# Attention and expert layer on one core: another order of TensorE's products inside a sequence, and the first norm's statistics on ScalarE

### What is the reference?

```python
def reference(x, ctx, Wq, bq, Wk, bk, Wv, bv, Wo, bo, router, gating, up, down):
    q, k, v = heads(_layernorm(x) @ Wq + bq), heads(ctx @ Wk + bk), heads(ctx @ Wv + bv)
    attn = softmax(einsum('bhqd,bhkd->bhqk', q, k) / sqrt(16))
    x = x + merge(einsum('bhqk,bhkd->bhqd', attn, v)) @ Wo + bo
    h = _layernorm(x)
    w, e = top_k(softmax(h @ router), 2)          # two experts for each token
    y = (silu(h @ gating[E]) * (h @ up[E])) @ down[E]
    return x + sum_over_chosen(softmax(w) * y)
```

### Which lines change?

On TensorE the order inside a sequence becomes: scores, values (at b = 3 a queries product), projection, keys or queries (at b = 3 the values), swap of the maxima, attention product, swapped scores. Before it was: scores, projection, values, attention product, swap of the maxima, keys or queries, swapped scores. Values and keys or queries now share one bank, and the projection has the other.

The statistics of the first norm, from group 2 on, move from VectorE's two bn_stats steps to ScalarE, as four sums at b = 3 and four squares of the centred x at b = 0 of the next group. With them the reciprocal deviation is made one group later, at the end of b = 0, and stored and repeated at b = 1 instead of b = 0. On VectorE three pieces of the routing move ahead of the subtraction of the maxima, and the scaling of the transposed x goes behind keep_raw. ScalarE's squares of x1 are spread in another way. The diff is cut; what is left out are names of banks, waits and the first two sequences.

```diff
@@ sync engine, stage_a @@
-                    if b == 0 and nxt and g > 0:
+                    if b == 1 and nxt and g > 0:
                         store_rstd(g + 1)
...
                     if b == 0 and nxt and g > 0:
+                        load_xT(g + 1)
+                    if b == 1 and nxt and g > 0:
                         repeat_rstd(g + 1)
-                        load_xT(g + 1)
...
                     if b == 2 and far:
-                        wait(sp, s_ln, (g + 2) * LN_STEPS)
+                        if g == 0:
+                            wait(sp, s_ln, 2 * LN_STEPS)
+                        else:
+                            wait(sp, s_x_stat, g * 8)
                         wait(sp, s_xbo, g + 2)
                         load_x(g + 2)
@@ GpSimd, stage_a @@
-                    if b == 3 and far:
-                        root(g + 2)
+                    if b == 0 and prev and nxt:
+                        root(g + 1)
@@ TensorE, stage_a @@
                     wait(pe, s_exp, i * 3 - 2)
-                    if two:
-                        project(i - 2, other_bank(i, 0))
-                    wait(pe, s_exp, i * 3 - 1)
...
                     if b < 3:
-                        values(u, b + 1, other_bank(i, 1))
+                        values(u, b + 1, other_bank(i, 0))
                     elif nxt:
-                        queries(g + 1, 1, other_bank(i, 1))
-                    if one:
-                        attend(i - 1, other_bank(i, 2))
+                        queries(g + 1, 1, other_bank(i, 0))
+                    wait(pe, s_exp, i * 3 - 1)
+                    if two:
+                        project(i - 2, other_bank(i, 1))
+                    if nxt and b < 3:
+                        wait(pe, s_vc, i + 2)
+                        if b < 2:
+                            keys(g + 1, 1 - u, b, other_bank(i, 0))
+                        else:
+                            queries(g + 1, 0, other_bank(i, 0))
+                    if nxt and b == 3:
+                        wait(pe, s_piece_c, min(5 + i, SEQS))
+                        values(1 - u, 0, other_bank(i, 0))
+                    wait(pe, s_exp, i * 3)
                     if b == 3 and prev2 and nxt:
                         places(g - 2, other_bank(i, 3)[:, 2 * P:3 * P])
                     swap_max(i, other_bank(i, 3))
...
-                    if nxt and b < 3:
-                        wait(pe, s_vc, i + 2)
-                        if b < 2:
-                            keys(g + 1, 1 - u, b, other_bank(i, 1))
-                        else:
-                            queries(g + 1, 0, other_bank(i, 1))
-                    if nxt and b == 3:
-                        wait(pe, s_piece_c, min(5 + i, SEQS))
-                        values(1 - u, 0, other_bank(i, 1))
...
-                    if b == 1 and nxt:
-                        wait(pe, s_turn, i)
-                        route_logits(g + 1, other_bank(i, 2))
+                    if b == 1 and nxt and g > 0:
+                        wait(pe, s_x1, i - 1)
+                        route_logits(g + 1, other_bank(i, 1))
...
+                    if one:
+                        attend(i - 1, other_bank(i, 2))
+                    if i == 1:
+                        wait(pe, s_turn, i)
+                        route_logits(1, other_bank(i, 2))
                     scores_swapped(i)
@@ ScalarE: new functions, and stage_a @@
+            def sum_x(g, b):
+                if b == 0:
+                    wait(act, s_x, g * 16 + 16)
+                    wait(act, s_ln, 2 * LN_STEPS)
+                    wait(act, s_square, (g - 2) * GROUP)
+                wait(act, s_x_stat, (g - 2) * 8 + b)
+                nc.scalar.activation(squares[:], x_sb[:, b, :], ACT.Identity, accum_out=stats[:, b, 0:1]).then_inc(s_x_stat, 1)
+
+            def square_x(g, b):
+                if b == 0:
+                    wait(act, s_ln, g * LN_STEPS)
+                    wait(act, s_square, (g - 2) * GROUP + 1)
+                wait(act, s_x_stat, (g - 2) * 8 + GROUP + b)
+                nc.scalar.activation(squares[:], x_sb[:, b, :], ACT.Square, bias=stats[:, b, 0:1], scale=-float(D),
+                                     accum_out=stats[:, b, 1:2]).then_inc(s_x_stat, 1)
...
                     if nxt and b == 3:
-                        copy_piece(g + 1, 1 - u, 3, other_bank(i, 1))
+                        copy_piece(g + 1, 1 - u, 3, other_bank(i, 0))
+                    if b == 3 and far:
+                        sum_x(g + 2, 0)
+                        sum_x(g + 2, 1)
                     if b == 2 and prev:
                         second_norm(g - 1, (0, 1))
                     if b < 3:
-                        copy_values(i + 1, other_bank(i, 1))
-                    if b == 3 and core:
-                        square_x1(i - 3)
+                        copy_values(i + 1, other_bank(i, 0))
+                    if b == 0 and prev and nxt:
+                        for k in range(GROUP):
+                            square_x(g + 1, k)
...
-                    if two and b != 2:
+                    if b == 1 and prev:
+                        square_x1(i - 3)
                         square_x1(i - 2)
...
+                    if b == 3 and far:
+                        sum_x(g + 2, 2)
+                        sum_x(g + 2, 3)
+                    if b == 3 or b == 0 and prev:
+                        square_x1(i - 3)
@@ VectorE: new function, and stage_a @@
+            def first_eps_summed(g):
+                wait(dve, s_x_stat, (g - 1) * 8)
+                wait(dve, s_rstd, g)
+                nc.vector.tensor_scalar(var_eps[:], stats[:, :, 1], float(D) ** -3, EPS, ALU.mult, ALU.add).then_inc(s_ln, LN_STEPS)
...
                     row_maxes(i)
-                    if b == 3 and far:
-                        first_stats(g + 2, (0, 1))
                     if two and b != 2:
-                        add_residual(i - 2, (b + 2) % GROUP, u if b > 1 else 1 - u, other_bank(i, 0))
-                    if b == 3 and far:
-                        first_stats(g + 2, (2, 3))
+                        add_residual(i - 2, (b + 2) % GROUP, u if b > 1 else 1 - u, other_bank(i, 1))
+                    if b == 0 and prev3:
+                        route_rows(g - 3)
+                    if b == 1 and prev2 and nxt:
+                        route_second(g - 2)
+                    if b == 2 and prev2 and nxt:
+                        route_third(g - 2)
...
-                    if b == 3 and far:
-                        first_eps(g + 2)
+                    if b == 0 and prev and nxt:
+                        first_eps_summed(g + 1)
...
-                    if b == 1 and nxt:
-                        scale_xT(g + 1)
...
-                    if b == 0 and prev3:
-                        route_rows(g - 3)
...
-                    if b == 1 and prev2 and nxt:
-                        route_second(g - 2)
                     if b == 2 and prev2 and nxt:
-                        route_third(g - 2)
                         route_fourth(g - 2)
...
                     if b == 1 and prev:
                         keep_raw(g - 1)
+                    if b == 1 and nxt:
+                        scale_xT(g + 1)
```

More of the change, by code:

```diff
@@ L218, in moe_attention @@
         s_ln, s_rstd, s_shift1, s_norm = (sem(n) for n in ("ln1_steps", "rstd_ready", "ln1_shift_ready", "x_normed"))
+        s_x_stat = sem("x_sums_and_squares")
         s_xt1, s_xt1c = sem("normed_swapped"), sem("normedT_ready")
@@ L728, in stage_a @@
                     wait(pe, s_exp, i * 3 - 2)
-                    if two:
-                        if i == 2:
-                            pe.wait_ge(s_wo, 16)
-                        project(i - 2, other_bank(i, 0))
-                    wait(pe, s_exp, i * 3 - 1)
                     if i == 0:
@@ L737, in stage_a @@
                     if b < 3:
-                        values(u, b + 1, other_bank(i, 1))
+                        values(u, b + 1, other_bank(i, 0))
                     elif nxt:
-                        queries(g + 1, 1, other_bank(i, 1))
-                    if one:
-                        attend(i - 1, other_bank(i, 2))
+                        queries(g + 1, 1, other_bank(i, 0))
+                    wait(pe, s_exp, i * 3 - 1)
+                    if two:
+                        if i == 2:
+                            pe.wait_ge(s_wo, 16)
+                        project(i - 2, other_bank(i, 1))
[9 more added lines that the diff above has]
+                    wait(pe, s_exp, i * 3)
                     if b == 3 and prev2 and nxt:
@@ L751, in stage_a @@
                         router_constants(other_bank(i, 3)[:, 2 * P:3 * P])
-                    if nxt and b < 3:
-                        wait(pe, s_vc, i + 2)
-                        if b < 2:
-                            keys(g + 1, 1 - u, b, other_bank(i, 1))
-                        else:
-                            queries(g + 1, 0, other_bank(i, 1))
```

(43 more changed lines are left out.)

### What did one profiled run look like?

One profiled execution on the slowest core, in us unless ns is written; L12 is line 12 of the kernel. 1 busy time (PEld: TensorE's weight loads), 2 busy tenths in 40 slices (PEclk: granted clock), 3 DMA queues, 4 the chain that ended last, 5 costly groups with the idle time before them and its releaser, 6 DMA issues.

```text
span 1224.5 us, 29941 instructions
## 1 busy us (share of the span) xinstructions
PE 1183.2 (97%) x10878; PEld 961.8 (79%) x10879; DVE 674.5 (55%) x1751; ACT 505.3 (41%) x806; POOL 425.4 (35%) x356
## 2 busy tenths in 40 slices
PE   7899999999999999899999999999999999999997
PEld 6566666666666666688888888888888888888997
DVE  3588999998899999744553222222222222222332
ACT  3355555555555555645422222222222222222452
POOL 3211344443344443326555422222223333333333
PEclk9899999999999999999999999999999999999999
DMA  6455666666665553425444433333333333333442
GB/s 176 118 151 151 182 182 185 185 184 177 182 183 182 167 148 118 107 53 101 76 79 79 70 51 50 51 52 52 52 50 50 50 50 51 52 52 44 54 53 36
DMA packets 180752, 125.01 MB, mean 102 GB/s; under 512 B 106241, under 2 KB 161793, under 8 KB 180641
## 3 DMA queue, kind: packets, MB, share of 16 engines
q1 hardware_dynamic: 153152, 85.37, 28.4%
q0 software_dynamic: 26400, 37.09, 17.5%
q10 hardware_dynamic: 1088, 1.05, 0.3%
HBM read 61.18 MB, written 45.49 MB: 87 GB/s over the span
## 4 chain that ended last, share of the span: by engine, by line
PE 57%; DVE 2%; DMA 1%; issue 1%; POOL 0%; DVEq 0%; POOLq 0%
PE banks L592 57%; DVE row_max L1118 1%; DMA out<-x_sb,token 1%; DVE att_rows L1130 0%; PE banks L631 0%; DVE attn L1138 0%; POOL out L539 0%; DVE attnT L1145 0%; PE banks L638 0%; PE banks L625 0%; PE banks L649 0%; DVE inv_sum L1135 0%; DVE q_less L1124 0%; DVE xn L1243 0%; DVE xnT L1347 0%
## 5 line engine op out<-in xcount | busy, mean ns | idle before, releaser
L539 POOL DMA_INDIRECT out<-x_sb,token x135 | 210.7, 1561 | 414.7 <-DVE x_sb L1474 355.2
L1468 DVE TENSOR_TENSOR heads<-qT,banks 128x1024 f32<-128x1024 f32 (+1 forms) x75 | 83.6, 1115 | 340.3 <-PE banks L592 340.3
L957 ACT ACTIVATE qT<-banks 128x1024 f32<-128x1024 f32 (+1 forms) x75 | 70.4, 939 | 462.5 <-PE banks L592 457.2
L592 PE MATMUL banks<-down_sb,heads 128*128 x1080 | 245.5, 379 | 0.9 <-DVE heads L1468 0.9
L592 PE MATMUL banks<-xnT,kT 128*128 128x256 f32 (+1 forms) x1216 | 242.8, 357 | 0.2 <-DVE xnT L1347 0.2
L592 PE MATMUL banks<-xnT,probs 128*128 128x256 f32 (+1 forms) x1184 | 238.4, 359 | 0.0
L592 PEld LDWEIGHTS banks<-xnT,kT 128*128 128x128 f32 x1216 | 212.1, 190 | 25.6 <-issue 0.4
L592 PEld LDWEIGHTS banks<-xnT,probs 128*128 128x128 f32 x1184 | 208.4, 190 | 25.1
L592 PEld LDWEIGHTS banks<-down_sb,heads 128*128 128x128 f32 x1080 | 204.0, 190 | 28.2 <-issue 1.1
L488 POOL DMA_INDIRECT sorted_x<-xn,slots_now x128 | 125.5, 980 | 219.1 <-PE banks L649 77.7
L1118 DVE TENSOR_REDUCE row_max<-banks 128x16 f32<-128x2048 f32 x64 | 146.5, 2289 | 14.1 <-PE banks L625 12.6
(11 more groups left out here) (191 smaller groups left out, 1170.2 us busy)
## 6 DMA issues: line engine op xcount, KB each, us to landing
xn<-sorted_x SPq DMA_DIRECT2D x240, 64.0 KB
x_sb<-in_x SPq DMA_DIRECT2D x16, 512.0 KB, 4.1
ctxT_sb<-in_ctx SPq DMA_DIRECT2D x16, 512.0 KB, 4.2
heads<-kT SPq DMA_DIRECT2D x128, 64.0 KB, 2.3
heads<-qT SPq DMA_DIRECT2D x128, 64.0 KB
xT_sb<-in_xT SPq DMA_DIRECT2D x16, 512.0 KB
out<-x SPq DMA_DIRECT2D x16, 512.0 KB
gate_sb<-_L_ffn_kernel_gating_EDF SPq DMA_DIRECT2D x8, 512.0 KB
```

The source lines that it names most:

```text
L539: pool.indirect_dma_start(out=out[:, :], out_offset=bass.IndirectOffsetOnAxis(ap=token[:, v, h:h + 1], axis=0), in_=ys[:, 2 * u + h, :], i ...
L592: last = nc.tensor.matmul(dst, lhsT, rhs, start=(i == 0), stop=(i == len(pairs) - 1))
L957: nc.scalar.activation(gatedT[:, 0:w * F], all_banks[:, 1024 * place:1024 * place + w * F], ACT.Silu).then_inc(s_silu, 1)
L1468: nc.vector.tensor_tensor(fusedT[:, u, 0:w * F], gatedT[:, 0:w * F], gate_up[:, 1024:1024 + w * F], ALU.mult).then_inc(s_fuse, 1)
```

### What were the times without the change?

| | |
|---|---|
| median of the runs | 1224.84 us |
| profiled execution, its own time | 1226.44 us |
| span of its profile | 1224.5 us |
| granted TensorE clock, mean | 0.996 |
| busy: TensorE / its weight loads | 1183.2 us (97%) / 961.8 us (79%) |
| busy: VectorE / ScalarE / GpSimd | 674.5 us (55%) / 505.3 us (41%) / 425.4 us (35%) |
| first stage | up to about 512 us of the span |
| one group of four, scores at 332.44 us to scores at 362.87 us | 30.43 us |
| scores, swapped scores, attention product of one sequence | 1.17, 1.17, 1.08 us |
| values, projection, one keys or queries product | 1.03, 1.16, 1.88 us |

### What did the forecast say?

The prediction took TensorE to set the time in the first stage, so that only its waits could change. Its sum was 1224.8 - 6 - 3 + 12 = 1228 us, with a range of 1213 to 1238 us.

### What happened to the run time?

Slower: a run takes 1.7% more time than it did.

The changed kernel takes 1246.9 us in the median (1242.5 to 1247.6, four runs), the kernel before 1224.6 us (1223.7 to 1225.1, four runs). The ratio is 1.0168, with a 95% interval of 1.0144 to 1.0192: slower by 22 us in the medians. The profiled execution has a span of 1245.8 us, 21 us more than the 1224.5 us before.

A forecast was written before the change was run, and what follows sets the result against it.

The forecast's parts named there:

- VectorE gets 0.8 us more between scores and swap: At b = 1 a longer product between scores and swap clears TensorE's waits of about 0.5 us for row maxima: 6 us won.
- Half of the wait for heads: TensorE's 6.4 us wait for the spread heads halves, as the deviations' repeat queues behind the spreads at b = 1: 3 us won.
- The queries product at b = 2 waits 0.7 us for the values' bank: At b = 2 of some 15 groups, late bank and late row maxima make 1.4 us of wait for 0.6 us: 12 us lost.
- The norm's part costs little: ScalarE's added sums and squares, about 5 us a group, mostly fit its idle time; at b = 3 exponentials may slip 0.2 us.
- The strongest way to the other side: VectorE not late at b = 2: most of 18 us of waits goes, some 0.5 us a group returns, 1214 us; faster had 0.36.

### Why was the prediction wrong in size and right in sign?

The prediction was 1228 us with a range of 1213 to 1238 us; the kernel takes 1246.9 us, 22 us more than before where 3 us more were forecast. Slower had a chance of 0.45, against 0.36 for faster, so that the sign came out right says little.

**The main cause of the 21 us** is one chain at b = 2, the third sequence of each group of four, new with the change. The queries product now writes the bank of the values, which ScalarE empties only behind half a second norm; that norm waits for a shift that VectorE makes after scaling the transposed x; and this shift comes later against TensorE than before, by 0.9 us in the turns that were compared. Of that, 0.3 us is VectorE's own way, in which it now waits 0.5 us for the attention product behind the swap, and 0.6 us is TensorE coming to b = 2 sooner. TensorE waits for the copy of the values 25.9 us in all, where it never did before, and the turn of b = 2 grows from 7.5 to 10.0 us. With the copy put ahead of the norm the kernel took 1237.0 us (10 us back), with half of the scaling left out 1231.4 us (15.5 us back). So a late VectorE, passed on in good part through ScalarE's order, is shown to carry most of the loss. What made VectorE late was read from the traces and not separated by a run. In three groups the wait grew to 2.05 us and more, and TensorE ran at a mean granted clock of 0.64 for 4.8 us behind it: 4.9 us of the loss.

Point by point:

- *VectorE gets 0.8 us more between scores and swap, 6 us won at b = 1.* Right: that turn fell by 0.65 us, and the wait for row maxima there from 5.0 to 0.6 us.
- *Half of the wait for heads, 3 us, goes.* Right in kind: it fell from 6.4 to 2.0 us.
- *The queries product at b = 2 waits 0.7 us for the values' bank, the maxima 0.7 us, in place of 0.6 us of wait before: 12 us.* The mechanism was right and this term of the sum was mis-sized, on both sides. I let ScalarE go straight from its exponentials to the norm and put the end of the copy at 3.7 us after the scores. But ScalarE stood idle for 1.27 us in a usual turn, waiting for VectorE's shift, and the copy ended 4.6 us after the scores; the wait for it was 1.5 us in a usual group and 25.9 us in all. I had seen both halves, the late scaling and the bank, and taken the first as a delay of the maxima alone; that the norm hangs on a shift queued behind the scaling was missed. The turn cost 9.2 us where I had reckoned with some 8.3 us. The credit was too large as well: only 8 turns of b = 2 had waited for maxima before, 4.1 us in all, and the sum takes off 0.6 us in each of 15, which with the 6 us of b = 1 is 15 us out of 11.9 us.
- *The norm's part costs little beyond 0.2 us at b = 3.* Wrong. The deviation is now made later, and its way over DRAM (GpSimd's root, a store, four spreads of heads, a repeat that took 5.86 us to land in the worst turn) ended in 6 groups after the scaling could have started, 4.8 us of wait for VectorE. With the repeat taking an old row the kernel took 1239.9 us, 7 us less, and all but one of the usual turns of b = 2 took 9.1 to 9.4 us. Part of the price is the slower clock behind the three longest waits: in one of them the repeat held VectorE 0.44 us and the turn was 2.2 us longer. This term was absent from the sum. With only the norm's part put in, the old order took 1238.8 us, 14 us of loss, through row maxima that came late (28.3 us of wait for 11.9 us). How much of that is ScalarE's added 52 us of work isn't shown.
- *Not foreseen:* the scores of b = 3 now wait for VectorE's residual, 0.2 us a group and 3.6 us in all, and in the last four sequences the swap waits 5.1 us for the maxima.
- *Not foreseen, on the other side:* the first five sequences take 7.0 us less. Before, TensorE stood still for 5.5 us at the third sequence and then ran slow, since VectorE centred the query weights only behind its first scaling, which waited 4.36 us for the repeat; now the weights are centred first. The new order alone has this gain (5.8 us), the norm's part alone has not.
- *The strongest way to the other side, most waits gone at 1214 us,* did not come about. It needed VectorE on time at b = 2; without bn_stats it is not busier, but its work there hangs on an attention product that comes later.

By stretches, the measured difference is -7.0 us over the first five sequences, +25.9 us up to sequence 57 and +2.5 us at the end, 21.4 us in all, which is the difference of the two starts of the expert stage. The 25.9 us here and the 25.9 us of waits for the copy are equal by chance: the stretch holds 23.9 us of those waits, 4.9 us of slower clock and some gains and losses beside them.

Whether another order of VectorE (the shift ahead of the scaling, say) would make the change worthwhile wasn't tried. With the copy first and an old row for the repeat it takes 1228.9 us, some 4 us more than the kernel before. What is left there isn't known: its waits for row maxima, 9.4 us, and for the queries less their maxima, 4.4 us, are together no more than before the change (11.9 and 3.4 us).

### What carries over to other kernels?

When products are reordered to cover one wait, list for each product the engine that frees its bank and what stands ahead of that reader in its own queue, to the third engine if need be: here a 0.16 us shift behind a 2 us scaling held a norm, a copy and then TensorE. The Trainium skill says, in PSUM — Partial Sum Buffer, section Engine vs sequencer instructions, that the queues of ScalarE and VectorE are strictly first in, first out; the trace agrees, since the copy of the values began at 263.05 us, 2.0 us after their product had ended (259.90 us and 1.13 us), behind a norm that itself waited for its shift. And a value that goes through DRAM has to be made with the landing time of the worst group in hand, not that of the usual one; where a longer wait brings TensorE's clock down, as three did here, the price is more than the wait.

### What did the runs show of the hardware?

In the kernel before, TensorE does nothing from 37 to 42 us of the span and then runs slow. Busy time of the engines in stretches: us, then busy us and instructions of TensorE, its weight loads, VectorE, ScalarE, GpSimd, then the granted clock, DMA share and GB/s:

```profile
37.00:42.00 5.00, 0.00 (x0) 0.00 (x0) 2.51 (x2) 1.71 (x3) 0.00 (x0) 0.88 0.49 93
42.00:48.00 6.00, 5.83 (x48) 4.53 (x52) 2.36 (x2) 0.08 (x1) 2.35 (x1) 0.53 0.02 6
48.00:52.00 4.00, 4.00 (x74) 2.56 (x70) 2.63 (x8) 0.99 (x2) 0.00 (x0) 1.00 0.72 259
```

The mean granted clock of 0.53 after the stillness is nearly all at the lower level, 1.2 GHz, and the scores took 2.09 us, for 1.17 us elsewhere:

```profile
42.17 2.09 PE L625 MATMUL banks<-heads 32*128 32x128 f32 x32 [5.53 <-issue]
```

The changed kernel has no such gap and a granted clock of 1.00 in the same stretch. So a wait of 5.5 us cost more than itself, about 3 us on top (0.47 of 6 us).

Shorter waits did it too. In the changed kernel the mean granted clock was 0.64 for 4.7 to 4.8 us behind TensorE's waits of 2.05, 2.74 and 3.44 us, where one queries product took up to 3.12 us instead of 1.98 us:

```profile
427.54 3.12 PE L597 MATMUL banks<-xnT,wq_sb 128*128 128x512 f32 x4 [2.05 <-ACT v_aug L974]
```

Behind each of these it cost 1.6 us, whatever the length of the wait. With the copy ahead of the norm one wait of 2.06 us had the same 0.64 behind it. Behind the usual wait of 1.53 us the clock stayed at 1.00, and so it did behind one of 2.20 us in the changed kernel (to 395.78 us of the span). So the length of a wait alone doesn't tell, in these rows, which of them is paid twice.
